# The front of a vision-transformer layer on one NeuronCore: the squares' two halves folded by GpSimd, the norm sums cut to one product each, and the hand-written order of the front replaced

## The chip, the cores and the metric

One core of one Trainium2 chip. The time is the device time of one execution in microseconds (us). The engines are TensorE (PE), VectorE (DVE), ScalarE (ACT), GpSimd (POOL) and the queue of SyncE (SP). Each runs its own list of instructions in order, and semaphores tie the lists together.

## The reference

The kernel computes a patch embedding, a gated linear attention and a soft mixture of experts, all in float32 apart from small bias products. 64 images of 37 tokens (2368 tokens) have 256 channels.

```
h  = concat(cls, patches(x) @ W.T + b) + pos_embed                 # 64 x 37 x 256
# attention layer (8 heads of 64)
xn = h / max(|h|, 1e-12) * sqrt(256) * gamma
q, k, v = split(xn @ W_qkv + b_qkv);  a = xn @ W_a + b_a            # a: re, im of each channel
mag, theta = |a|, angle(a)
p  = exp(cumsum(log_sigmoid(mag))) * cos(cumsum(theta))             # over the 37 tokens
q *= scale * p;  k /= max(p, 1e-10)
h  = layernorm(h + ((q @ k.T) masked causally @ v) @ W_out + b_out)
# soft mixture of 64 experts with 32 slots each
logits = h @ phi_w.T + phi_b;  D = softmax over slots;  C = softmax over experts
Y = C @ (tanh(norm(D.T @ h)) @ expert_w + expert_b)
out = layernorm(h + Y)
```

## The kernel before

The program has two parts. The front (up to about 390 us of the profiled span) does the embedding and the attention layer. The back does the experts and is not touched by the change.

The front works on four quarters of the images, q = 0 to 3, with 14, 18, 18 and 14 images. For each quarter and on each engine there is a small function per step, and the work is the same list of steps for every quarter:

- POOL copies the loaded image rows in patch order (`patch_order`, L464), PE turns them (`turn_patches`, L1234), ACT copies the turned patches from PSUM (`patch_copy`, L535), PE multiplies with the embedding weights (`embed`, L1247) and DVE adds the position (`embed`, L759).
- The norm: ACT squares h (`norm_square`, L542), PE sums the squares over the 256 channels with a matrix of ones (`norm_sum`, L1260), DVE takes a maximum (`norm_max`, L767), ACT takes logarithm and exponential (L547, L552), DVE refines and scales (`norm_refine`, L773 to L775, `norm_scale`, L782), ACT puts the result in token order (`token_order`, L558).
- The gates, in two halves h of the 37 tokens: PE `gate` (L1278), ACT `gate_copy` (L575), then a chain of ACT and DVE steps on the planes of the quarter. On DVE these are `gate_square` (L788, L792), `gate_max` (L796), `gate_flag` (L800), `gate_sum` (L804), `phasor_plane` (L810) and `phasor_both` (L816).
- The scan over the tokens on DVE: for each token t = 1 to 36 a product (`scan_products`, L834) and a sum (`scan_sums`, L841) that needs it. `scan(q, t)` is the two in a row.
- The inverse of the real part, per half: DVE `inverse_clamp` (L849), ACT logarithm and exponential (L610, L614), DVE `inverse_rest` (L853), `inverse_step` (L857).
- Queries and keys: 16 blocks a quarter, u = 16q to 16q+15. PE `query` (L1295) writes one of two PSUM banks, DVE `project` (L874) empties it. `query(u)` waits for `project(u - 2)`.
- The attention in 22 groups of three images: `scores` (L1320), DVE `mask_half` (L897), `values` (L1307, L1309), `attended` (L1334), `out_product` (L1344 to L1349), DVE `out_stats` (L905 to L911), POOL `out_rstd` (L469), DVE `out_norm` (L917). `out_product` has one PSUM bank, so the next one waits for `out_norm` of the group before. The scores of a quarter's first group wait for all its 16 projects.
- Near the end DVE folds a bias into phi_w in four steps (`fold_phi`, L884) and PE turns it (`turn_phi`, L1359). Then PE turns the stored h (`turn_h1`, L1365) and the logits of the back begin (L1450).

Every engine's list for the front is written out by hand as a sequence of calls; nothing reorders it. PSUM banks, the two query buffers and the planes of quarters q and q+2, which share their place, are guarded by semaphores. The norm sum of the kernel before reads both channel halves:

```
for a in range(2):
    for k in range(KD):
        at = nsq_at + k * T * BS[q] + a * n
        ins = t_.matmul(PS[:, 6 + a, 0:n], ones, arena[:, at:at + n], start=k == 0, stop=k == KD - 1)
```

Of the kernel before, what the change touches and what calls it, by code (L numbers as in the profile page):

```python
# [6 lines left out]
def vit_tower_kernel(nc, x, tok_w, tok_b, cls_token, pos_embed, gamma, w_qkv, b_qkv, w_a, b_a,  # L7
# [8 lines left out]
    T = pos_embed.shape[1]  # L16
# [12 lines left out]
    BS = [14, 18, 18, 14]  # L29
# [24 lines left out]
    with ctx:  # L54
# [199 lines left out]
        c_im = sem("c_im")  # L254
# [180 lines left out]
        def _(pool):  # L435
# [22 lines left out]
            def patch_order(q):  # L458
                xp = SIDE * BS[q]
                for kc in range(KC):  # L460
                    pool.wait_ge(d_x[kc // 2], 16 * (q + 1))
                    need(pool, xt_tr, 2 * KC * (q - 1) + 2 * kc + 2 if q else 0)
                    src = xnat[0:xp, kc // 2, 8 * (kc % 2):8 * (kc % 2) + 8].rearrange("p i (w j) -> p w i j", j=PATCH)
                    g_.tensor_copy(xord[0:xp, kc].rearrange("p w (i j) -> p w i j", j=PATCH), src).then_inc(x_ord, 1)  # L464
# [6 lines left out]
            for q in range(XQ):  # L471
                patch_order(q)
            for g in range(NG):
                out_rstd(g)
# [45 lines left out]
        def _(act):  # L520
# [120 lines left out]
            patch_copy(0, 10); patch_copy(1, 0); patch_copy(1, 1); norm_square(0)  # L641
            for u in range(2, 6):
                patch_copy(1, u)
            norm_log(0); patch_copy(1, 6); patch_copy(1, 7); norm_exp(0)
            for u in range(8, 12):
                patch_copy(1, u)
# [3 lines left out]
            gate_squares(0, 0); gate_log(0, 0); gate_copy(0, 1, 0); patch_copy(2, 1); patch_copy(2, 2); gate_mag(0, 0)  # L650
            gate_exp(0, 0); gate_log1p(0, 0); patch_copy(2, 3); patch_copy(2, 4); gate_copy(0, 1, 1); patch_copy(2, 5)
            patch_copy(2, 6); gate_scale(0, 0); patch_copy(2, 7); patch_copy(2, 8); norm_square(1); patch_copy(2, 9)
            patch_copy(2, 10); gate_copy(0, 1, 2); patch_copy(2, 11); norm_log(1); gate_copy(0, 1, 3); norm_exp(1)
            gate_squares(0, 1); patch_copy(3, 0); patch_copy(3, 1); gate_log(0, 1); patch_copy(3, 2); patch_copy(3, 3)
            gate_mag(0, 1); token_order(1); patch_copy(3, 4); patch_copy(3, 5); gate_exp(0, 1); gate_log1p(0, 1)
            patch_copy(3, 6); patch_copy(3, 7); norm_square(2); gate_scale(0, 1)
            for u in range(8, 12):
                patch_copy(3, u)
            gate_copy(1, 0, 0); norm_log(2); norm_exp(2); gate_copy(1, 0, 1); token_order(2); inverse_log(0, 0)
            gate_copy(1, 0, 2); inverse_exp(0, 0); norm_square(3); gate_copy(1, 0, 3); gate_squares(1, 0)  # L660
            gate_copy(1, 1, 0); norm_log(3); norm_exp(3); gate_copy(1, 1, 1); gate_log(1, 0); gate_copy(1, 1, 2)
            gate_mag(1, 0); gate_exp(1, 0); gate_copy(1, 1, 3); gate_log1p(1, 0); gate_squares(1, 1); gate_scale(1, 0)
            token_order(3); inverse_log(0, 1); inverse_exp(0, 1); gate_log(1, 1); gate_copy(2, 0, 0); gate_mag(1, 1)
            gate_copy(2, 0, 1); gate_exp(1, 1); gate_log1p(1, 1); gate_copy(2, 0, 2); gate_scale(1, 1)
            gate_copy(2, 0, 3); gate_squares(2, 0); gate_copy(2, 1, 0); gate_copy(2, 1, 1); gate_log(2, 0)
            gate_copy(2, 1, 2); gate_mag(2, 0); gate_copy(2, 1, 3); gate_exp(2, 0); gate_squares(2, 1); value_copy(0)
            inverse_log(1, 0); attended_copy(0); inverse_exp(1, 0); value_copy(1); gate_log1p(2, 0); gate_log(2, 1)
            value_copy(2); value_copy(3); attended_copy(1); gate_scale(2, 0); value_copy(4); attended_copy(2)
            gate_mag(2, 1); gate_exp(2, 1); attended_copy(3); gate_log1p(2, 1); inverse_log(1, 1); attended_copy(4)
            inverse_exp(1, 1); gate_scale(2, 1)  # L670
            for c in range(4):
                gate_copy(3, 0, c)
            gate_squares(3, 0); gate_copy(3, 1, 0); gate_copy(3, 1, 1); gate_log(3, 0); gate_copy(3, 1, 2)
            gate_mag(3, 0); gate_copy(3, 1, 3); gate_exp(3, 0); gate_squares(3, 1); gate_log1p(3, 0); value_copy(5)
            value_copy(6); gate_scale(3, 0); attended_copy(5); value_copy(7); attended_copy(6); inverse_log(2, 0)
            inverse_exp(2, 0); attended_copy(7)
            for i in range(8, 11):
                value_copy(i)
            gate_log(3, 1); attended_copy(8); value_copy(11); gate_mag(3, 1); gate_exp(3, 1); gate_log1p(3, 1)
# [58 lines left out]
        def _(dve):  # L738
# [208 lines left out]
            for t in range(8, 11):  # L947
                scan(0, t)
# [5 lines left out]
            for t in range(21, 25):  # L954
                scan(0, t)
# [15 lines left out]
            for t in range(13, 20):  # L971
                scan(1, t)
# [17 lines left out]
            for t in range(7, 10):  # L990
                scan(2, t)
# [213 lines left out]
        def _(pe):  # L1205
# [169 lines left out]
            for u in range(4):  # L1375
                turn_patches(1, u)
# [207 lines left out]
```

## Time and profile before

| | |
|---|---|
| median of 3 runs | 895.16 us (894.12 to 896.0) |
| the profiled execution's own time | 894.34 us |
| its span, first to last instruction | 892.6 us |
| around the span | 1.74 us |
| PE busy | 835.2 us (94%) |
| DVE busy | 692.5 us (78%) |
| ACT busy | 323.8 us (36%) |
| POOL busy | 219.4 us (25%) |
| granted TensorE clock, mean | 0.985 |

The span is what the trace covers; the profiled execution took 1.74 us more than it. The trace's times count from the span's start. A float32 product appears as two matmul rows in the trace, a transposition as one.

### The profile page before, as it was taken

The numbers are of one execution on the slowest core, as the hardware profiler recorded it, in microseconds if no ns is written. First come the engines' busy times: TensorE is split into PE (matmuls) and PEld (weight loads), VectorE is DVE, ScalarE is ACT, GpSimd is POOL, SyncE is SP. The second block draws the span as 40 slices with busy tenths as digits, with TensorE's granted clock in tenths as the row PEclk, the third lists the DMA queues.
The fourth block names the chain that finished last, engine by engine and source line by source line (L and its number), as shares of the span: only waits on it lengthen the run. The fifth ranks groups of instructions, "written<-read, shape, count | busy, mean of one in ns | idle before, by whom it ended". The sixth has DMA issues, their size and how long they took to land. (4 is left out here: it accounts for less than half of the span.)

```text
span 892.6 us, 11294 instructions
## 1 busy us (share of the span) xinstructions
PE 835.2 (94%) x4192; PEld 589.0 (66%) x4192; DVE 692.5 (78%) x1192; ACT 323.8 (36%) x494; POOL 219.4 (25%) x165
## 2 busy tenths in 40 slices
PE   6899998897999999988999998999998899998997
PEld 5777765555766766744666664666665488887886
DVE  1449999999999998417999898999998755666652
ACT  2466684824643121333233222433332512212210
POOL 4311000001001000001322322222224355556551
PEclk9999999999999999979999999999999999999999
DMA  7600020000000030312445531143535634334300
GB/s 216 170 19 1 1 94 1 1 1 11 12 9 11 16 105 17 99 41 93 161 147 164 139 121 48 72 161 122 194 136 187 234 113 151 107 110 150 113 18 15
DMA packets 45976, 79.93 MB, mean 90 GB/s; under 512 B 6098, under 2 KB 34274, under 8 KB 45922
## 3 DMA queue, kind: packets, MB, share of 16 engines
q1 hardware_dynamic: 45922, 79.21, 27.2%
q8 instruction: 34, 0.56, 0.3%
q14 instruction: 20, 0.16, 0.1%
HBM read 54.43 MB, written 24.77 MB: 89 GB/s over the span
## 5 line engine op out<-in xcount | busy, mean ns | idle before, releaser
L1450 PE MATMUL PS<-arena 128*128 128x512 f32 x304 | 144.7, 611 | 7.5 <-DVE arena L1059 5.1
L1462 PE MATMUL PS<-arena 128*128 128x256 f32 x608 | 141.0, 381 | 0.0
L1462 PEld LDWEIGHTS PS<-arena 128*128 128x128 f32 x608 | 113.7, 189 | 34.3 <-issue 20.3
L1503 PE MATMUL PS<-arena 128*128 128x256 f32 x608 | 134.7, 378 | 0.0
L483 POOL TENSOR_TENSOR arena<-arena 128x1024 f32<-128x1024 f32 x38 | 72.3, 1902 | 213.0 <-DVE arena L1066 213.0
L1503 PEld LDWEIGHTS PS<-arena 128*128 128x128 f32 x608 | 113.5, 189 | 15.9
L497 POOL TENSOR_TENSOR arena<-arena 128x1024 f32<-128x1024 f32 x38 | 91.0, 2416 | 74.2 <-DVE arena L1141 70.7
L695 ACT ACTIVATE arena<-arena 128x1024 f32<-128x1024 f32 x38 | 40.2, 1059 | 177.3 <-DVE arena L1072 177.3
L1450 PEld LDWEIGHTS PS<-arena 128*128 128x128 f32 x304 | 57.5, 194 | 64.0 <-issue 52.7
L716 ACT ACTIVATE arena<-PS 128x512 f32<-128x512 f32 x76 | 40.3, 599 | 137.1 <-PE PS L1494 137.1
L469 POOL TENSOR_TENSOR arena<-arena 111x1 f32<-111x1 f32 (+1 forms) x22 | 15.9, 721 | 300.4 <-DVE arena L911 300.4
L1295 PE MATMUL PS<-arena 128*128 128x266 f32 (+3 forms) x256 | 73.1, 428 | 8.4 <-DVE arena L874 8.4
L1049 DVE TENSOR_REDUCE arena<-PS 128x16 f32<-128x512 f32 x76 | 49.5, 666 | 27.3 <-PE PS L1450 27.3
L1278 PE MATMUL PS<-arena 128*128 128x266 f32 (+3 forms) x256 | 68.7, 416 | 1.9 <-ACT arena L575 1.5
L1295 PEld LDWEIGHTS PS<-arena 128*128 128x128 f32 x256 | 47.3, 192 | 32.3 <-DVE arena L874 13.0
L1134 DVE TENSOR_REDUCE arena<-arena 128x64 f32<-128x2048 f32 x18 | 67.0, 3722 | 0.8 <-DMA arena<-lg_scratch 0.8
L834 DVE TENSOR_TENSOR arena<-arena 128x224 f32<-128x224 f32 (+1 forms) x144 | 61.1, 424 | 1.8
L1278 PEld LDWEIGHTS PS<-arena 128*128 128x128 f32 x256 | 48.3, 195 | 17.5 <-ACT arena L575 3.7
L1185 DVE TENSOR_TENSOR arena<-PS,arena 128x256 f32<-128x256 f32 x19 | 8.1, 425 | 65.4 <-PE PS L1503 65.4
L1247 PE MATMUL PS<-arena 128*128 128x252 f32 (+1 forms) x192 | 51.7, 424 | 1.5 <-ACT arena L535 1.5
L1494 PE MATMUL PS<-arena 128*128 128x128 f32 x304 | 39.1, 276 | 11.9 <-POOL arena L497 11.3
L874 DVE SCALAR_TENSOR_TENSOR arena<-PS,arena 128x266 f32<-128x266 f32 (+3 forms) x64 | 45.8, 735 | 4.5 <-PE PS L1295 4.0
(137 smaller groups left out, 1264.3 us busy)
## 6 DMA issues: line engine op xcount, KB each, us to landing
lg_scratch<-arena SPq DMA_DIRECT2D x38, 512.0 KB, 3.0
arena<-lg_scratch SPq DMA_DIRECT2D x19, 1024.0 KB, 5.4
arena<-in_L_ffn_expert_w_dram SPq DMA_DIRECT2D x32, 512.0 KB, 5.5
arena<-in_x_dram SPq DMA_DIRECT2D x6, 648.0 KB
arena<-in_x_dram SPq DMA_DIRECT2D x6, 504.0 KB
out_dram<-arena SPq DMA_DIRECT2D x18, 128.0 KB, 1.8
h_scratch<-arena SPq DMA_DIRECT2D x20, 111.0 KB
arena<-in_L_ffn_phi_w_dram SPq DMA_DIRECT2D x1, 2048.0 KB, 9.6
```

The lines of the kernel that those rows point to most:

```text
L483: g_.tensor_tensor(dn[n % 2].rearrange("p (n s) -> p n s", s=SL), dl[n % 3].rearrange("p (n s) -> p n s", s=SL), ssum[n % 2].unsqueeze(2). ...
L497: g_.tensor_tensor(part, part, weight[t % 2][:, h].unsqueeze(1).to_broadcast([NP, HE, SL]), ALU.mult).then_inc(f_cn, 1)
L834: v.tensor_tensor(four, last, by, ALU.mult).then_inc(sc_step, 1)
L874: v.scalar_tensor_tensor(dst, PS[:, 2 + u % 2, 0:(t1 - t0) * b].rearrange("p (t b) -> p t b", b=b), bq[:, s, c:c + 1], chunk(q, 1 - s, c)[ ...
L1049: v.tensor_reduce(smx[:, s * part:(s + 1) * part], lg[:, s * part:(s + 1) * part], AX.X, ALU.max).then_inc(m_max, 1)
L1134: v.tensor_reduce(part_sum[par], lc[t % LB].rearrange("p (h n s) -> p h s n", h=2, s=SL), AX.X, ALU.add).then_inc(f_sum, 1)
L1247: ins = t_.matmul(PS[:, 4 + j % 2, 0:n], tokWT[:, kc, e * NP:(e + 1) * NP], patchT(q)[:, kc, half * PH:(half + 1) * PH, :].rearrange("p w ...
L1278: ins = t_.matmul(PS[:, u % 2, 0:(t1 - t0) * b], wa[:, k, c * 2 * NP + p:(c + 1) * 2 * NP:2], half_of(q, k, h), start=k == 0, stop=k == KD ...
L1295: ins = t_.matmul(PS[:, 2 + u % 2, 0:(t1 - t0) * b], wqkv[:, k, at:at + NP], half_of(q, k, h), start=k == 0, stop=k == KD - 1)
L1450: ins = t_.matmul(bank, h1T[:, t, k], phiT[:, k, cols], start=k == 0, stop=k == KD - 1)
L1462: ins = t_.matmul(PS[:, 4 + b, (j % 2) * D:(j % 2 + 1) * D], dn[n % 2][:, j * NP:(j + 1) * NP], h1[:, t, :], start=False, stop=False, skip ...
L1503: ins = t_.matmul(PS[:, 6 + t % 2, 0:D], ct[t % 2][:, s], yt[:, s], start=s == 0, stop=s == SC - 1)
```

## The change

It has two parts.

First, GpSimd gets four new instructions, `norm_fold(q)`: it adds the two channel halves of the squares of a quarter (518 or 666 columns), and `norm_sum` on PE then needs two products in place of four. `norm_sum(q)` waits for `norm_fold(q)`, which waits for ACT's `norm_square(q)`. On POOL `norm_fold(0)` stands behind `patch_order(2, 0)`, the other three behind the last `patch_order`.

Second, the call sequences of PE, ACT and DVE for the whole front are replaced. Apart from the norm sums each engine makes the same calls as before, in another order.

```diff
+            def norm_fold(q):
+                n = T * BS[q]
+                pool.wait_ge(n_sq, q + 1)
+                one, two = arena[:, nsq_at:nsq_at + n], arena[:, nsq_at + n:nsq_at + 2 * n]
+                g_.tensor_tensor(one, one, two, ALU.add).then_inc(n_fold, 1)
+
+            for kc in range(6):
+                patch_order(0, kc)
+            for kc in range(6):
+                patch_order(1, kc)
+            patch_order(2, 0); norm_fold(0)
+            for kc in range(1, 6):
+                patch_order(2, kc)
+            for kc in range(6):
+                patch_order(3, kc)
+            for i in range(1, 4):
+                norm_fold(i)
...
             def norm_sum(q):
                 n = T * BS[q] // 2
                 pe.wait_ge(s_const, 5)
-                pe.wait_ge(n_sq, q + 1)
+                pe.wait_ge(n_fold, q + 1)
                 need(pe, n_mx, q)
                 for a in range(2):
-                    for k in range(KD):
-                        at = nsq_at + k * T * BS[q] + a * n
-                        ins = t_.matmul(PS[:, 6 + a, 0:n], ones, arena[:, at:at + n], start=k == 0, stop=k == KD - 1)
+                    at = nsq_at + a * n
+                    ins = t_.matmul(PS[:, 6 + a, 0:n], ones, arena[:, at:at + n], start=True, stop=True)
                 ins.then_inc(n_mm, 1)
```

Of the call sequences, ACT's first part and the PE list from `query(58)` on:

```diff
-            gate_squares(0, 0); gate_log(0, 0); gate_copy(0, 1, 0); patch_copy(2, 1); patch_copy(2, 2); gate_mag(0, 0)
-            gate_exp(0, 0); gate_log1p(0, 0); patch_copy(2, 3); patch_copy(2, 4); gate_copy(0, 1, 1); patch_copy(2, 5)
+            patch_copy(2, 1); gate_squares(0, 0); gate_copy(0, 1, 0); patch_copy(2, 2); patch_copy(2, 3)
+            gate_log(0, 0); patch_copy(2, 4); gate_mag(0, 0); gate_copy(0, 1, 1); gate_exp(0, 0); patch_copy(2, 5)
+            gate_log1p(0, 0)
...
-            for u in range(58, 64):
-                query(u)
-            out_product(16); scores(17); turn_phi(0); turn_phi(1); scores(18); attended(17); turn_phi(2); scores(19)
+            query(58); query(59); values(20); query(60); query(61); out_product(15); query(62); query(63); values(21)
+            scores(17); out_product(16); scores(18); attended(17); turn_phi(0); scores(19); attended(18)
```

PE's list at its start, before: turns of the patches of quarter 0 and 1 (columns 84 and 108), the norm sum of quarter 0 (L1260), `embed(1, 0)`, the four gates of the first half, `embed(1, 1)`, one gate of the second half. The count is that of the instructions in the program.

```order
L1247 MATMUL PS<-arena 128x252 x24
L1234 MATMUL PS<-arena 128x108 x12
L1260 MATMUL PS<-arena 128x259 x4
L1234 MATMUL PS<-arena 128x108 x27
L1247 MATMUL PS<-arena 128x324 x6
L1278 MATMUL PS<-arena 128x266 x16
L1247 MATMUL PS<-arena 128x324 x6
L1278 MATMUL PS<-arena 128x252 x4
```

The same place of PE's list now (L1262 is `turn_patches`, L1275 `embed`, L1287 `norm_sum`, L1305 `gate`):

```order
L1275 MATMUL PS<-arena 128x252 x24
L1262 MATMUL PS<-arena 128x108 x15
L1287 MATMUL PS<-arena 128x259 x2
L1262 MATMUL PS<-arena 128x108 x24
L1275 MATMUL PS<-arena 128x324 x6
L1305 MATMUL PS<-arena 128x266 x16
L1262 MATMUL PS<-arena 128x108 x6
L1305 MATMUL PS<-arena 128x252 x4
L1262 MATMUL PS<-arena 128x108 x3
L1275 MATMUL PS<-arena 128x324 x6
```

The norm sum has half the products and stands one turn later, and `embed(1, 1)` has moved behind two turns, the first gate of the second half and one more turn.

DVE's list around the blocks 27 to 31 of quarter 1, before: `project` (L874, columns 18x18), `inverse_step` (L857), then the second half of quarter 2's gates, `gate_sum` (L804), `phasor_plane` (L810) and `phasor_both` (L816), between and behind the projects.

```order
L874 SCALAR_TENSOR_TENSOR arena<-PS,arena 128x18x18
L857 SCALAR_TENSOR_TENSOR arena<-arena 128x1296
L834 TENSOR_TENSOR arena<-arena 128x288
L874 SCALAR_TENSOR_TENSOR arena<-PS,arena 128x18x18 x2
L841 TENSOR_TENSOR arena<-arena 128x2x72
L911 TENSOR_SCALAR arena<-arena 111x1
L804 SCALAR_TENSOR_TENSOR arena<-arena 128x1296
L874 SCALAR_TENSOR_TENSOR arena<-PS,arena 128x18x18 x2
L834 TENSOR_TENSOR arena<-arena 128x288
L810 SCALAR_TENSOR_TENSOR arena<-arena 128x1296
L841 TENSOR_TENSOR arena<-arena 128x2x72
L816 SCALAR_TENSOR_TENSOR arena<-arena 128x2x1296
```

DVE's list now, where `project(24)` and `project(25)` stand (L835 is `phasor_plane`, L841 `phasor_both`, L859 `scan_products`, L866 `scan_sums`, L874 `inverse_clamp`, L899 `project`, L930 to L936 `out_stats`):

```order
L835 SCALAR_TENSOR_TENSOR arena<-arena 128x1296
L866 TENSOR_TENSOR arena<-arena 128x2x72
L841 SCALAR_TENSOR_TENSOR arena<-arena 128x2x1296
L859 TENSOR_TENSOR arena<-arena 128x288
L930 BN_STATS arena<-PS 111x6
L866 TENSOR_TENSOR arena<-arena 128x2x72
L933 BN_AGGR arena<-arena 111x2
L874 TENSOR_SCALAR arena<-arena 128x1296
L859 TENSOR_TENSOR arena<-arena 128x288
L899 SCALAR_TENSOR_TENSOR arena<-PS,arena 128x18x18 x2
```

The three gate steps of half (2, 1), which stood behind `project(29)`, stand ahead of `project(24)` now; `gate_sum(2, 1)` is eleven rows further up.

POOL's list, now (L463 is `patch_order`, L474 `norm_fold`, L468 `out_rstd`); before, the copies stood in three rows (x6, x12, x6) with nothing between them:

```order
L463 COPY arena<-arena 84x768 x6
L463 COPY arena<-arena 108x768 x7
L474 TENSOR_TENSOR arena<-arena 128x518
L463 COPY arena<-arena 108x768 x5
L463 COPY arena<-arena 84x768 x6
L474 TENSOR_TENSOR arena<-arena 128x666 x2
L474 TENSOR_TENSOR arena<-arena 128x518
L468 TENSOR_TENSOR arena<-arena 111x1 x4
```

The first fold stands behind one copy of quarter 2, the others behind the last copy of quarter 3.

## Rows read from the trace of the kernel before

**Rows 1.** Busy time by stretch of the front: us, busy (instructions) of each engine, clock

```profile
0.00:70.00 70.00, 59.70 (x283) 47.34 (x284) 25.13 (x39) 31.64 (x59) 22.96 (x38) 1.00 0.47 129
70.00:134.00 64.00, 62.59 (x272) 46.47 (x270) 61.97 (x124) 45.89 (x63) 1.26 (x2) 1.00 0.10 34
134.00:222.00 88.00, 75.81 (x385) 48.08 (x384) 84.53 (x151) 43.75 (x52) 3.58 (x3) 0.96 0.01 3
222.00:355.00 133.00, 132.53 (x824) 90.73 (x823) 123.58 (x281) 45.15 (x65) 8.98 (x13) 1.00 0.09 28
```

**Rows 2.** What PE waited for, 134 to 222 us: us in total, times, longest

```profile
PE PS L1295 <- DVE arena L874: 7.3, 6, 3.0
```

**Rows 3.** PE's timeline: start, us, instruction, [idle before <-releaser]

```profile
218.39 2.45 PE L1295 MATMUL PS<-arena 128*128 128x324 f32 x8 [1.02 <-DVE arena L874]
221.39 1.39 PE L1295 MATMUL PS<-arena 128*128 128x342 f32 x4 [0.56 <-DVE arena L874]
...
351.92 2.99 PE L1295 MATMUL PS<-arena 128*128 128x252 f32 x12 [0.47 <-DVE arena L874]
...
359.48 1.03 PE L1320 MATMUL PS<-arena 64*111 64x111 f32 x16 [0.30 <-DVE arena L897]
...
379.30 0.29 PE L1344 MATMUL PS<-arena 65*111 65x256 bf16 x1 [0.97 <-DVE arena L917]
...
384.54 2.86 PE L1349 MATMUL PS<-arena 128*74 128x256 f32 x8
```

**Rows 4.** What DVE waited for, 69.7 to 218 us

```profile
DVE arena L874 <- PE PS L1295: 1.4, 1, 1.4
DVE arena L905 <- PE PS L1349: 0.6, 1, 0.6
DVE arena L792 <- ACT arena L583: 0.4, 1, 0.4
```

**Rows 5.** DVE's timeline

```profile
35.35 0.70 DVE L767 TENSOR_SCALAR arena<-PS 128x518 f32<-128x518 f32 x1 [3.43 <-PE PS L1260]
...
51.69 1.27 DVE L788 SCALAR_TENSOR_TENSOR arena<-arena 128x1064 f32<-128x1064 f32 x1 [7.53 <-ACT arena L575]
...
69.72 0.93 DVE L834 TENSOR_TENSOR arena<-arena 128x224 f32<-128x224 f32 x1
...
72.84 0.39 DVE L834 TENSOR_TENSOR arena<-arena 128x224 f32<-128x224 f32 x1
73.27 0.28 DVE L841 TENSOR_TENSOR arena<-arena 128x112 f32<-128x112 f32 x1
...
104.70 0.39 DVE L834 TENSOR_TENSOR arena<-arena 128x224 f32<-128x224 f32 x1
105.01 0.71 DVE L849 TENSOR_SCALAR arena<-arena 128x1064 f32<-128x1064 f32 x1
...
217.57 1.38 DVE L874 SCALAR_TENSOR_TENSOR arena<-PS,arena 128x324 f32<-128x324 f32 x2
...
219.04 1.51 DVE L804 SCALAR_TENSOR_TENSOR arena<-arena 128x1296 f32<-128x1296 f32 x1
...
223.68 2.87 DVE L816 SCALAR_TENSOR_TENSOR arena<-arena 128x2592 f32<-128x2592 f32 x1
```

**Rows 6.** PE's and ACT's timeline at the start

```profile
33.32 1.99 PE L1260 MATMUL PS<-arena 128*128 128x259 f32 x8 [0.53 <-ACT arena L542]
...
59.68 1.09 ACT L602 ACTIVATE arena<-arena 128x1064 f32<-128x1064 f32 x1
```

**Rows 7.** POOL's timeline

```profile
33.43 1.66 POOL L464 COPY arena<-arena 108x768 f32<-108x768 f32 x2 [7.05 <-DMA arena<-in_x_dram]
...
68.79 1.61 POOL L464 COPY arena<-arena 84x768 f32<-84x768 f32 x1 [1.42 <-PE PS L1234]
71.82 0.86 POOL L464 COPY arena<-arena 84x768 f32<-84x768 f32 x1 [1.42 <-PE PS L1234]
```

**Rows 8.** POOL's costliest group: busy, mean ns of one

```profile
L483 POOL TENSOR_TENSOR arena<-arena 128x1024 f32<-128x1024 f32 x38 | 72.3, 1902 | 213.0 <-DVE arena L1066 213.0
```

More of the change, by code:

```diff
@@ L674, in _ @@
[L674 to L679, printed above, removed]
-            gate_scale(3, 1); attended_copy(9); value_copy(12); attended_copy(10); inverse_log(2, 1); value_copy(13)
@@ L686, in _ @@
+            attended_copy(20)
+            for j in range(3, 7):
+                phi_copy(j)
             attended_copy(21); phi_copy(7)
@@ new lines, in _ @@
+            embed(1, 1); gate_sum(0, 0); embed(1, 2); phasor_plane(0, 0); phasor_both(0, 0); embed(1, 3); scan(0, 1)
+            scan(0, 2); gate_square(0, 1); embed(2, 0); scan_products(0, 3); norm_max(1); scan_sums(0, 3)
+            gate_max(0, 1); scan_products(0, 4); gate_flag(0, 1); scan_sums(0, 4); scan_products(0, 5); embed(2, 1)
+            norm_refine(1); scan_sums(0, 5); norm_scale(1, 0); scan_products(0, 6); embed(2, 2); scan_sums(0, 6)
+            norm_scale(1, 1); scan_products(0, 7); gate_sum(0, 1); scan_sums(0, 7); embed(2, 3); scan_products(0, 8)
@@ L1398, in _ @@
                 query(u)
-            scores(0); gate(2, 0, 1); scores(1); gate(2, 0, 2); scores(2); query(17); gate(2, 0, 3)
-            for c in range(4):
+            scores(0)
+            for c in range(1, 4):
+                gate(2, 0, c)
+            gate(2, 1, 0); scores(1); query(17)
+            for c in range(1, 4):
                 gate(2, 1, c)
-            values(0); values(1); attended(0); values(2); scores(3); attended(1); values(3); out_product(0); scores(4)
-            values(4); attended(2); query(18); query(19); gate(3, 0, 0)
@@ L1404, in _ @@
-            for u in range(20, 26):
+            scores(2); values(0); values(1); attended(0); values(2); scores(3); attended(1); values(3); values(4)
+            scores(4); out_product(0); query(18); query(19); gate(3, 0, 0); query(20); attended(2)
+            for u in range(21, 26):
                 query(u)
             out_product(1); attended(3); out_product(2); attended(4)
-            for u in range(26, 33):
+            for u in range(26, 32):
                 query(u)
-            scores(5)
+            out_product(3)
@@ L1433, in _ @@
-            attended(20); scores(21); turn_phi(5); turn_phi(6); out_product(19); attended(21); turn_phi(7)
+            gate(3, 1, 0); scores(5); out_product(4)
+            for c in range(1, 4):
+                gate(3, 1, c)
+            scores(6); values(5); values(6); scores(7); attended(5); values(7); attended(6); scores(8); out_product(5)
+            query(32); scores(9); query(33); attended(7); values(8); values(9); scores(10); out_product(6)
+            attended(8); values(10); query(34); query(35); values(11); query(36); query(37); out_product(7); query(38)
```

325 lines of the change are left out of this document (163 added, 162 removed).

## Prediction

> **What bounds the kernel now.** I read the busy time by stretches first, since the mean over the span hides that the front has two different limits [rows 1]. From 70 to 134 us both engines are full: PE is busy 62.59 of 64 us and DVE 61.97. From 134 to 222 us DVE is full (84.53 of 88) and PE is not (75.81). From 222 to 355 us PE is full (132.53 of 133). So DVE sets the pace up to about 222 us, and PE from there on.
>
> The waits say the same. Between 134 and 222 us PE waited 7.3 us for `project` (L874) alone [rows 2]. The last of these waits stand in front of `query(30)` at 218.39 us and `query(32)` at 221.39 [rows 3]. After that PE waits for nobody until 351 us. The moment at which PE starts `query(30)` is therefore the hinge: what PE still has to do then, plus the few waits of the tail, is when the front ends. The end is the last product of `out_product(21)`, whose row runs from 384.54 to 387.40 us [rows 3]; the back begins behind it. Nothing in the back is changed, so I carry a shift of that moment through one to one.
>
> `query(30)` waits for `project(28)`, which DVE starts at 217.57 [rows 5]. From the first scan product at 69.72 that is 147.85 us, of which DVE waited 2.4 in the three waits listed and 0.3 in a shorter one [rows 4, 5]. The remaining 145.2 us are work.
>
> **The change part by part.**
>
> *The norm sums.* `norm_sum(0)` takes 1.99 us on PE [rows 6]; with half its products it takes about 1.0. Over four quarters that takes some 4 us from PE. All four stand before `query(30)`, where PE has more than 10 us of waits to spare, so at the end this is worth nothing. Only the latency counts. POOL's new instruction is not in the trace. The nearest row is the 1024-column product of the back, 1.90 us [rows 8], so by columns 518 cost 0.96 and 666 cost 1.24 us; nothing at all is the bound below and 1.9 the bound above, and I take 1.0 for fold 0. It stands behind `patch_order(2, 0)`, and that copy cannot start before 33.43, when its image data has landed, one of two in 1.66 us [rows 7]. So the fold runs from 34.3 to 35.3, the shortened norm sum to 36.3. Now the sum is done at 35.31 and `norm_max(0)` starts at 35.35 [rows 5, 6]. That is 0.95 later, of which one patch copy fewer between ACT's logarithm and exponential gives 0.4 back. The turns of quarter 1 also wait behind the sum, so `embed(1, 0)` and the first gates come 0.9 to 1.1 later, and `gate_square(0, 0)`, which waits for the last gate copy, at about 52.5 where it was 51.69 [rows 5].
>
> *The order at the start.* `embed(1, 1)` now stands behind `gate(0, 1, 0)`, and on ACT a patch copy and a gate copy that need PE behind that embed stand ahead of `gate_mag` and `gate_exp` of (0, 0). Following the lists, PE's embed ends at 57.7, the second of the copies is served at 60.5, and `gate_log1p(0, 0)` ends at 63.0, against 60.77 now [rows 6]. `phasor_both(0, 0)` still ends about where it did, since `embed(1, 3)` was moved behind it; but that embed has to wait for PE until 69.8 and takes DVE 1.2 us. So the scan starts at 71.0 in place of 69.72: **+1.3**. Bounds: 0 if the copies are served sooner, 2.3 if not.
>
> *The order on DVE up to project(28).* I compared which calls stand ahead of it in the two lists. Nearly all are the same. Added are `gate_sum`, `phasor_plane` and `phasor_both` of (2, 1), which stood behind it: 1.51, another 1.51 of the same shape, and 2.87 [rows 5]. Taken away is one scan product. Start to start, with the overlap of neighbours, that makes **+5.3**. Against it, a scan product that is followed at once by its own sum holds DVE for 0.43 us, and one with another step between for 0.31 [rows 5]. There are 56 such dependent neighbours up to that point in place of 62: 6 times 0.12 is **-0.7**.
>
> *DVE's waits up to there.* They were 2.7 us. In the new lists PE reaches `embed(3, 2)`, `embed(3, 3)` and `query(0)` about 2 us later against DVE than before, which by the sums of work along both lists makes some 2.6 us of waits by 121 us; later ACT's steps of (2, 1) are just in time. The folds 2 and 3 fall where DVE is full. The trace shows what POOL does to DVE there: the copies of 68.79 and 71.82 end at 70.40 and 72.68, and DVE's product at 69.72 takes 0.93 us where a later one takes 0.39 [rows 5, 7]. So a fold can hold DVE for its own length, 1.2 us, but most of that falls into time in which DVE would wait for PE. I take 3.5 us in all, **+0.8**; bounds 0 and 7.5 (all folds in full and another 1 us where PE's clock drops). The Trainium skill ("SBUF — State Buffer", "SBUF: two separate sides") says that GpSimd and a VectorE instruction with two SBUF inputs take the port pair exclusively, for the whole instruction; by that rule, and with the trace agreeing, the folds would add up to 3.5 us to DVE instead of about 1, and the sum would come out 2.5 us higher.
>
> `query(30)` then starts at 218.39 + 1.3 + 5.3 - 0.7 + 0.8 = 225.1, which is **+6.7**.
>
> *PE from there on.* The set of calls behind `query(30)` is the same in both lists, so PE has the same work. Some waits go. The 0.56 in front of `query(32)` goes, since `out_product(3)` and gates stand there now; the 0.47 and 0.30 of 351.92 and 359.48 are filled, because `values(19)` to `values(21)` were moved between the last queries; the 0.97 at 379.30 is filled by two turns of phi moved behind `out_product(17)` [rows 3]. With 0.2 for a shorter one that is **-2.5**. What stays is the chain of `out_product`, statistics and `out_norm` of the last groups, since there is one bank for it. DVE has 5 us less work left at `query(30)` than it had, so it stays ahead of PE.
>
> The end of the front moves by +6.7 - 2.5 = +4.2. The profiled execution took 894.34 us (892.6 of span and 1.74 around it), 0.8 below the median of the three runs; the sum is made against it: 894.34 + 4.2 = 898.5, and as likeliest I give **898.5 us**.
>
> **The rivals.** A measurement of this kernel tells a difference from none from about 0.2%, or 1.8 us.
>
> *The hinge moves less (no change).* If the start is level and DVE never waits, `query(30)` moves by 5.3 - 0.7 - 2.7 = +1.9, and with the 2.5 recovered the end is at -0.6: 893.8 us. For it speaks that PE has waits to spare in the first half; against it that PE is 2 us later at the start. Anywhere between this and half my shift is "no change", 893.4 to 897.0. Chance 0.23.
>
> *PE's clock (faster).* The last product of the front takes 2.86 us where its fellows take 1.90, because the granted clock fell to half behind the pauses of the tail [rows 3]. If the filled waits keep it at full in the tail and in the first logits, 1 to 3 us come back there. It decides only if the hinge moves by less than 2 us as well: 893.8 - 2.7 = 891.1 us. Chance 0.13.
>
> *The pause before the projects grows (slower still).* PE is done with `attended(4)` some 5 us before `project(24)` comes, since three gate steps stand ahead of it. If the clock halves there, a query takes 2.2 in place of 1.1 us, and with all folds in full on DVE the hinge moves by 4 more: 902.5 us. Chance 0.2.
>
> *PE is not rigid.* If `gate(3, ...)` and `scores(5)` gain from the early phasor of (2, 1), PE would use it; but they wait for `project(31)`, which is late too. I give this no chance of its own.
>
> **How the numbers follow.** My case has 0.44, slower still 0.2, no change 0.23, faster 0.13. Low end 893.6, near the case without waits; high end 903.0, the case of growing pauses. Slower by over 0.2% takes my case and the one above it, 0.64; within 0.2%, 0.23; faster, 0.13.
>
> **What would show it.** `norm_max(0)` starts near 36.3 and the first scan product near 71.0. `project(28)` starts near 224.3 and `query(30)` near 225.1, with longer waits of PE for `project` before. Behind it PE has no waits up to `scores(17)`. The last product of `out_product(21)` ends 4 us later, and the back has its old length. I am wrong if `query(30)` starts before 222, or if PE's busy time between it and the end has fallen.

## The result, and the profile after

The changed kernel takes 903.0 us (median of 4 runs, 898.21 to 905.5) where the kernel before takes 895.12 (894.12 to 896.0). The ratio is 1.0096, with a 95% interval of 1.0074 to 1.0119. It is slower, as forecast, but by 8 us and not by 3 to 4. Measured again on three chips the ratio was 1.0087, 1.0099 and 1.0081. The mean of the four, 1.0091, is +8.1 us.

The profiled execution of after took 898.21 us (span 896.5), which is 3.9 above that of before and nearly my number. It is the shortest of its four runs. The busy time by stretch, in the columns of [rows 1]:

```profile
0.00:70.00 70.00, 57.77 (x275) 45.86 (x276) 25.06 (x36) 30.57 (x58) 25.19 (x39) 1.00 0.46 129
70.00:134.00 64.00, 62.00 (x269) 45.95 (x266) 60.80 (x119) 43.77 (x59) 6.34 (x4) 1.00 0.09 34
134.00:222.00 88.00, 68.93 (x356) 45.26 (x356) 85.31 (x148) 47.28 (x55) 3.40 (x3) 0.88 0.01 3
222.00:355.00 133.00, 132.29 (x810) 90.29 (x810) 123.78 (x280) 45.49 (x66) 12.13 (x13) 0.99 0.09 27
```

From 134 to 222 us PE is busy 68.93 us where it was 75.81, and its granted clock is 0.88 where it was 0.96. In each of the other stretches the busy times of PE and DVE differ by at most 2 us from those before. What PE waited for in that stretch (before [rows 2]):

```profile
PE PS L1322 <- DVE arena L899: 15.8, 4, 7.9
```

`query` (L1322) waits 15.8 us for `project` (L899), where it waited 7.3 before. PE's timeline at the places of [rows 3]:

```profile
220.50 7.09 PE L1322 MATMUL PS<-arena 128*128 128x324 f32 x16 [4.41 <-DVE arena L899]
228.30 2.45 PE L1322 MATMUL PS<-arena 128*128 128x324 f32 x8 [0.71 <-DVE arena L899]
...
391.12 1.90 PE L1376 MATMUL PS<-arena 128*74 128x256 f32 x8
```

`query(30)` starts at 228.30, 9.9 us later than before. I had said 6.7. The last product of the front starts 6.6 us later. Ahead of `query(30)`, queries 26 to 29 stand behind a pause of 4.41 us and take 7.09 us for 16 rows, where eight of the same shape take 2.45 just behind them. The granted clock was 0.50 from 220.5 to 225 us and 0.92 from there to 228, so about half of them ran at the lower of the two clocks (1.2 GHz). DVE and POOL (before [rows 5, 7]):

```profile
36.88 0.70 DVE L792 TENSOR_SCALAR arena<-PS 128x518 f32<-128x518 f32 x1 [4.51 <-PE PS L1287]
...
71.51 0.38 DVE L859 TENSOR_TENSOR arena<-arena 128x224 f32<-128x224 f32 x1
...
91.04 2.25 DVE L841 SCALAR_TENSOR_TENSOR arena<-arena 128x2016 f32<-128x2016 f32 x1
93.21 1.55 DVE L859 TENSOR_TENSOR arena<-arena 128x224 f32<-128x224 f32 x1
```

```profile
33.66 0.86 POOL L463 COPY arena<-arena 108x768 f32<-108x768 f32 x1 [7.28 <-DMA arena<-in_x_dram]
34.49 1.10 POOL L474 TENSOR_TENSOR arena<-arena 128x518 f32<-128x518 f32 x1
...
91.50 3.02 POOL L474 TENSOR_TENSOR arena<-arena 128x666 f32<-128x666 f32 x1 [16.06 <-ACT arena L556]
```

The first scan product is at 71.51 (I had said 71.0), `project(28)` at 227.47 (224.3). A fold of 518 columns takes 1.10 us. The fold of quarter 2 began at 91.50 and took 3.02, because it first stood behind DVE's `phasor_both` (91.04 to 93.29). Then DVE's scan product, which takes 0.38 elsewhere, took 1.55, as it stood behind the fold (to 94.52). Each engine holds the other up.

Of the two signs of being wrong that I had named, one came true: PE's busy time from `query(30)` to the end of the front fell from 164.2 to 162.2 us.

### The profile page after: what moved, and what is told of

Its sections match the earlier page's. It is cut to its first block, busy times and chain, and to the rows that moved or that the text cites. A ratio compares the mean times of both kernels' runs of the same rounds, so it can differ in the third digit from the quotient of the medians.

```text
span 896.5 us, 11266 instructions
## 1 busy us (share of the span) xinstructions
PE 830.1 (93%) x4176; PEld 588.1 (66%) x4176; DVE 697.1 (78%) x1192; ACT 325.4 (36%) x494; POOL 230.0 (26%) x169
## 4 chain that ended last, share of the span: by engine, by line
PE 73%; DVE 11%; POOL 6%; issue 3%; DMA 3%; SPq 2%; ACT 2%; POOLq 0%; DVEq 0%
PE PS L1488 15%; PE PS L1476 14%; PE PS L1305 7%; PE PS L1529 7%; PE PS L1322 7%; POOL arena L511 5%; PE PS L1336 4%; DVE arena L1162 4%; PE PS L1275 4%; PE PS L1376 4%; PE PS L1347 2%; PE PS L1361 2%; DMA arena<-in_x_dram 2%; PE PS L1520 1%; PE PS L1510 1%
## 5 line engine op out<-in xcount | busy, mean ns | idle before, releaser
L1476 PE MATMUL PS<-arena 128*128 128x512 f32 x304 | 142.6, 604 | 7.5 <-DVE arena L1087 5.1
L1322 PE MATMUL PS<-arena 128*128 128x266 f32 (+3 forms) x256 | 76.9, 445 | 17.1 <-DVE arena L899 17.1
L468 POOL TENSOR_TENSOR arena<-arena 111x1 f32<-111x1 f32 (+1 forms) x22 | 19.4, 880 | 259.3 <-DVE arena L936 259.3
L1322 PEld LDWEIGHTS PS<-arena 128*128 128x128 f32 x256 | 50.4, 203 | 39.5 <-DVE arena L899 20.5
L1305 PE MATMUL PS<-arena 128*128 128x266 f32 (+3 forms) x256 | 67.6, 415 | 1.3 <-ACT arena L589 0.7
L859 DVE TENSOR_TENSOR arena<-arena 128x224 f32<-128x224 f32 (+1 forms) x144 | 62.2, 432 | 2.0
L1305 PEld LDWEIGHTS PS<-arena 128*128 128x128 f32 x256 | 48.3, 195 | 16.3 <-ACT arena L589 1.5
L1275 PE MATMUL PS<-arena 128*128 128x252 f32 (+1 forms) x192 | 51.9, 425 | 1.2 <-ACT arena L549 1.2
L899 DVE SCALAR_TENSOR_TENSOR arena<-PS,arena 128x266 f32<-128x266 f32 (+3 forms) x64 | 46.0, 735 | 4.3 <-PE PS L1322 3.9
```

Source lines behind the costliest of these rows:

```text
L859: v.tensor_tensor(four, last, by, ALU.mult).then_inc(sc_step, 1)
L1275: ins = t_.matmul(PS[:, 4 + j % 2, 0:n], tokWT[:, kc, e * NP:(e + 1) * NP], patchT(q)[:, kc, half * PH:(half + 1) * PH, :].rearrange("p w ...
L1305: ins = t_.matmul(PS[:, u % 2, 0:(t1 - t0) * b], wa[:, k, c * 2 * NP + p:(c + 1) * 2 * NP:2], half_of(q, k, h), start=k == 0, stop=k == KD ...
L1322: ins = t_.matmul(PS[:, 2 + u % 2, 0:(t1 - t0) * b], wqkv[:, k, at:at + NP], half_of(q, k, h), start=k == 0, stop=k == KD - 1)
L1476: ins = t_.matmul(bank, h1T[:, t, k], phiT[:, k, cols], start=k == 0, stop=k == KD - 1)
```

## The experiments

All times are medians; "before" was run on the same chip beside each kernel, and stood at 892.78, 891.7, 892.83, 893.85 and 893.19 us in the five groups.

### The change again, and its halves

**again**: the changed kernel as it is.

> The changed kernel as it is, once more. Theory A (the extra time over the sum is TensorE's clock, and it differs from one execution to the next): runs spread over several us, at least 898 to 904, and each follows its mean granted clock, 898 us at 0.982 and 905 at 0.972; the kernel before spreads over less than 2.5 us. Theory B (the 898.21 us of the profiled execution was only a lucky time, the cost is fixed work that my sum lacks): runs bunch near 903 whatever the clock, and the new trace has query(30) later than 228.3 us at the same granted clock.

901.05 us (898.98 to 901.64), 1.0087 [1.0068, 1.0105]. `query(30)` is no later than in the first trace. But the runs do not follow their mean clock (900.48 at 0.968, 901.64 at 0.980), and the kernel before spread over 5 us (890.8 to 895.87) and not under 2.5, so theory A is not shown in this form.

**fold_only**: orders of before, with the fold and short sums.

```
+            patch_order(2, 0); norm_fold(0)
...
+            norm_fold(1); patch_order(3, 5); norm_fold(2); norm_fold(3)
...
-                        ins = t_.matmul(..., start=k == 0, stop=k == KD - 1)
+                    ins = t_.matmul(..., start=True, stop=True)
```

> The orders of before, with the fold on POOL and norm sums of two products (fold 1 stands before the last patch copy of POOL). Theory A (the fold is nearly free, its cost is about 1 us at the start and some blocking of DVE): +0.5 to +2 us, 895.6 to 897. Rival (most of the measured +8 is the fold: port sharing with DVE's scan and a later start): +5 or more, 900 us and above.

902.29 us, 1.0099 [1.0071, 1.0127]: the rival. The fold, with the sums that wait for it, costs as much in the old order as the whole change. In its trace the first scan product is at 72.71, `norm_max(1)`, early in the old order, waits until 77.41 (before 71.44) and `project(28)` is at 227.12. POOL and DVE of fold_only at the fold of quarter 2:

```profile
98.71 1.36 POOL L474 TENSOR_TENSOR arena<-arena 128x666 f32<-128x666 f32 x1 [19.81 <-ACT arena L555]
```

```profile
98.05 0.27 DVE L854 TENSOR_TENSOR arena<-arena 128x112 f32<-128x112 f32 x1
98.35 0.39 DVE L847 TENSOR_TENSOR arena<-arena 128x224 f32<-128x224 f32 x1
98.78 1.42 DVE L854 TENSOR_TENSOR arena<-arena 128x112 f32<-128x112 f32 x1
```

A scan sum of 0.27 us takes 1.42 beside the fold: it ends when the fold has ended. Here DVE pays the fold's whole length. From the first scan product to `project(28)` DVE's work is 148.6 us where it was 145.2, which is 3.4 for three folds of 3.9 us, and its waits are 5.8 for 2.7.

**order_only**: orders of after, four products and no fold.

```
-                pe.wait_ge(n_fold, q + 1)
+                pe.wait_ge(n_sq, q + 1)
```

> The orders of after, with no fold and norm sums of four products as before. Theory A (the order moves the hinge query(30) by 6 to 9 us and lowers PE's clock): +6 us or more over before, 901 to 903, and within 2 us of after. Rival (the fold carries the loss): within 2 us of before, 894 to 897.

902.64 us, 1.0102 [1.0077, 1.0126]: as theory A has it, but it isn't proof of it, as fold_only costs as much. The halves do not add up (9.5 and 9.9 against 8.3 together): the new order belongs to the fold. With four products DVE waits 9.0 us up to `project(28)` where after waits 4.3. But one number can be read here. Without waits (those over 0.12 us) DVE works 150.0 us between the first scan product and `project(28)`, against 151.6 in after and 145.2 before. The order is worth +4.8 (I had 5.3 - 0.7 = 4.6), and the folds +1.6. And the start is late without any fold: the first scan product is at 72.93, with a granted clock of 0.93 from 20 to 45 us.

### Parts of the order and of the fold

**late_gates**: three gate steps put back behind the projects.

```
 DVE  -gate_sum(2, 1) behind scan_products(1, 32); -phasor_plane(2, 1), phasor_both(2, 1) around scan_sums(1, 35)
      +gate_sum(2, 1) behind project(29); +phasor_plane(2, 1), phasor_both(2, 1) behind project(31)
 ACT  gate_scale(2, 1) from ahead of attended_copy(4) to behind inverse_exp(1, 1)
```

> After, with gate_sum, phasor_plane and phasor_both of (2, 1) put back behind project(28), project(29) and project(31) on DVE, and gate_scale(2, 1) behind inverse_exp(1, 1) on ACT. Theory A (these three steps are the +5.3 term, and with the clock that halves in the pause ahead of them more): query(30) starts 5 to 7 us earlier, near 222, and the time falls by 4 to 8 us, to 895 to 899. Rival (PE is bound by something else there, or the steps are only moved to a place where they cost as much): within 1.5 us of after, 901.5 or more.

900.59 us, 1.0076 [1.0053, 1.01], against 1.0087 for after on the same chip: no gain that can be told. Its trace, the longest of its runs (896.96 to 904.62), has the first scan product at 75.75. Behind that `project(28)` comes after 154.6 us, in after after 156.0. DVE has 5 us less work but waits 8.1 us, for `out_product` above all.

**folds_two**: no fold for quarters 2 and 3, whose sums have four products.

```
-            for i in range(1, 4):
-                norm_fold(i)
+            norm_fold(1)
```

> After, with the folds of quarters 2 and 3 left out (their norm sums are of four products again). Theory A (those two folds block DVE for 1.2 and 0.5 us, as POOL and DVE share the way to SBUF): DVE's work between the first scan product and project(28) falls from 151.6 to about 150.0 us, and the time by 1 to 2 us, to 899 to 900. Rival (what the folds take from DVE lies in time it would have waited; PE's longer norm sums give it back): within 1 us of after.

903.96 us, 1.0135 [1.0102, 1.0168]. DVE's work did fall from 151.6 to 150.3 us, so the blocking is real. But DVE then waits 7.6 us and not 4.3, since PE's sums are longer. The rival's mechanism decided, and by more than it said: the ratio lies above the four of after (1.0081 to 1.0099), though no after was run beside it.

**fold_first**: fold 0 ahead of the copy that waits for image data.

```
-            patch_order(2, 0); norm_fold(0)
+            norm_fold(0); patch_order(2, 0)
```

> After, with norm_fold(0) ahead of patch_order(2, 0) on POOL. Theory A (fold 0 waits behind a copy whose image data lands anywhere between 33.2 and 35.2 us, and PE stands still behind it): the fold starts near 33.4 us in each execution, norm_max(0) near 35.8, the first scan product at 70 to 71 and never at 75; the median falls by 1 to 3 us, to 898 to 900. Rival (the start's delay is hidden behind the gates' chain of ACT and PE): no change, 900.5 or more.

899.34 us, 1.0087 [1.0065, 1.0108]. First scan product at 71.24. Among after's own ratios (1.0081 to 1.0099) that shows nothing by itself; the three kernels side by side below do.

**filler**: idle products in PE's pauses.

```
+            def keep_busy(times):
+                for _ in range(times):
+                    t_.matmul(PS[:, 4, 0:342], wqkv[:, 0, 0:NP], half_of(1, 0, 0), start=True, stop=True)
...
+            pe.wait_ge(h0_cp, 4 * XQ)
+            keep_busy(11)     # ahead of query(10); 4 ahead of out_product(2), 6 of query(26), 3 of out_product(21)
```

> After, with idle products put into PE's pauses: 11 ahead of query(10), 4 ahead of out_product(2), 6 ahead of query(26), 3 ahead of out_product(21), each writing a PSUM bank that nobody reads. Theory A (the pauses make the granted clock fall, and the half clock behind them lengthens queries 26 to 29 and what follows): the granted clock stays at 1.00 from 134 to 236 us, queries 26 to 29 take 4.6 us and not 7.1, query(30) starts 1 to 2 us earlier, the median falls by 1.5 to 4 us, to 897 to 899.5, and the runs lie closer together. Rival (the half clock lies in time in which PE waits for DVE anyway): within 1 us of after, 900 to 902.

901.84 us, 1.0114 [1.0088, 1.014]: the rival, for the time. The granted clock from 134 to 236 us rose from 0.88 to 0.97, and `project(28)` came 1.2 us sooner behind the first scan product (154.8 for 156.0). That is all the lower clock was worth there. The first scan product was at 75.67 in this trace, 4.2 later than in the first trace of after, and so this execution was no shorter.

**tail_on_before**: before, with the late part of after's lists, each engine cut at another point.

> The kernel before with the tail's order of after: PE's list behind out_product(13), ACT's behind value_copy(18), DVE's behind scan_sums(2, 36); no fold. Theory A (the tail of the new order recovers PE's waits, about 2.5 us by my sum): 1.5 to 3 us faster than before, 889.5 to 891. Rival (the waits of the tail were only moved there, and what was recovered in after's trace came from elsewhere, DVE being ahead): within 1 us of before, 892 to 894.

906.04 us, 1.0164 [1.0138, 1.019]. This one was badly cut: DVE's list changes over at 285 us and PE's near 345, so the two serve each other out of turn in between, where PE waited 5.7 and 4.3 us. It says nothing about the tail.

### The start

**again2**: after once more.

> The changed kernel once more, beside the three below. Theory C (the extra time over the sum has two sources: the profiled execution of before carried 10.2 us of half clock behind the front, which most of its executions do not, and the start of after has two courses, the first scan product at 71 us or, where fold 0 comes late and the clock falls, at 75.7): median about 8 us over before, single runs between 898 and 905, a trace with the first scan product at either 71 or 75.7 us and project(28) 155.9 us behind it in both cases. Rival (the spread comes from another place): a slow run whose scan starts at 71 us.

902.33 us, 1.0099 [1.0078, 1.012]. Its profiled execution, 902.79 us, is one of the longer ones, and it has the late start: POOL's fold, PE's norm sum, DVE's first scan product.

```profile
34.76 1.10 POOL L474 TENSOR_TENSOR arena<-arena 128x518 f32<-128x518 f32 x1
```

```profile
32.78 0.80 PE L1262 MATMUL PS<-arena 108*128 108x108 f32 x6 [1.18 <-issue]
36.00 2.07 PE L1287 MATMUL PS<-arena 128*128 128x259 f32 x4 [2.42 <-POOL arena L474]
```

```profile
74.35 0.38 DVE L859 TENSOR_TENSOR arena<-arena 128x224 f32<-128x224 f32 x1
```

PE stands 2.42 us for the fold (1.02 in the first trace). Then its two products (four rows) take 2.07 us where they took 1.11, and the turns and the embed behind them are slow too: the granted clock from 20 to 45 us is 0.80, in the first trace 1.00. `project(28)` is 155.7 us behind the first scan product, as ever. So the late start goes straight through.

**filler_fold_first**: fold_first and filler together.

> After, with norm_fold(0) ahead of patch_order(2, 0) and with the idle products of the filler kernel. Theory C (fold 0 is early in each execution, and the clock stays up in the pauses): the first scan product at 71 to 72 us, project(28) 154.8 us behind it, median 1.5 to 3.5 us below again2. Rival (the start's late course has nothing to do with the fold's place): a spread like again2's and a median within 1 us of it.

898.66 us, 1.0062 [1.0044, 1.008], 3.7 below again2 on the same chip. First scan product at 70.62, `project(28)` 154.4 behind it.

**again3, fold_first2, fold_later**: three places of fold 0, side by side. fold_later has it behind `patch_order(2, 1)`.

```
-            patch_order(2, 0); norm_fold(0)
+            patch_order(2, 0); patch_order(2, 1); norm_fold(0)
```

> The changed kernel, as the measure for the three below: 8 to 10 us over before, runs between 898 and 905.

> The kernel fold_first again, beside again3. Theory C (the late course of the start is caused by fold 0 standing behind the copy that waits for image data): the trace has the first scan product at 70 to 71.5 us, the median is 1.5 to 3 us below again3. Rival (the late course comes by itself): within 1 us of again3, and a first scan product at 74 or later can occur.

> After, with norm_fold(0) one patch copy later, behind patch_order(2, 1): the fold starts 0.85 us later. Theory C: PE's pause ahead of norm_sum(0) is longer in each execution, so the clock falls to half there each time, the first scan product never stands before 74 us, and the median is 1.5 us or more above again3. Rival (only the delay counts, not the clock): 0.8 us above, with the first scan product at 72.3.

| | fold 0 | norm_max(0) | first scan product | us | ratio |
|---|---|---|---|---|---|
| fold_first2 | 32.41 | 35.06 | 72.40 | 899.37 | 1.0063 [1.0043, 1.0082] |
| again3 | 33.90 | 36.30 | 72.47 | 901.69 | 1.0081 [1.0062, 1.01] |
| fold_later | 35.23 | 38.58 | 74.95 | 903.27 | 1.0098 [1.0077, 1.0119] |

The medians step by 2.3 and 1.6 us with the fold's place, as theory C said; the intervals of neighbours overlap, those of the ends barely do. The traces also show that it is not the whole story. The one of fold_first2, the longest of its six runs, has no wait of PE for the fold, and yet the clock fell to 0.80 from 20 to 45 us, which put the scan at 72.40. PE had stood 1.72 us ahead of the turn before the norm sum there, where it stands 1.0 in most of the others. The place of the fold moves the start; when the clock falls there is not decided by it alone.

### Both of before's ends, and the clock

**late_gates_mended**: late_gates, fold_first and the idle products.

> late_gates with norm_fold(0) ahead of patch_order(2, 0) and with the idle products. Theory C: the first scan product at 70.6 to 71.5 us, DVE no longer waits 3.1 us for out_product(2), so project(28) stands 151 to 152.5 us behind it (154.4 with the three steps ahead), near 222.5. What the end gains is less, since the three steps then stand ahead of the gates that need them: 895 to 898. Rival (they cost nothing ahead of project(28), as DVE would wait there anyway): project(28) 154 us or more behind the first scan product.

898.92 us, 1.0061 [1.0043, 1.0078], the same as filler_fold_first (1.0062). First scan product at 70.48, `project(28)` only 153.8 behind it, 0.55 less than with the steps ahead, which by the numbers is nearer to the rival. DVE's waits from 200 to 225 us, and PE's and DVE's timelines (L1397 is the idle product):

```profile
DVE arena L930 <- PE PS L1376: 3.1, 2, 1.9
DVE arena L899 <- PE PS L1322: 1.6, 1, 1.6
```

```profile
215.18 3.73 PE L1397 MATMUL PS<-arena 128*128 128x342 f32 x12
218.76 3.49 PE L1322 MATMUL PS<-arena 128*128 128x324 f32 x12
...
216.41 1.41 DVE L899 SCALAR_TENSOR_TENSOR arena<-PS,arena 128x324 f32<-128x324 f32 x2
```

`out_stats` (L930) waits for `out_product`. Of this, 1.7 us is one `out_product` still at the lower clock, and some 0.6 the idle products in front of the next. The wait for `project` comes from the idle products too: `project(24)`, which frees the bank of `query(26)`, ended at 217.20, but `query(26)` stood behind them until 218.76. Without them `project(28)` would have stood near 152.3 us (an estimate: 153.8 less 1.5), within the range of theory C, so at this point the run cannot tell the two apart. The end it can tell: from `project(28)` to the end of the front it takes 168.5 us (so does late_gates), where after and filler_fold_first take about 165.5. The three steps behind `project(28)` lose there 3.0 us, at least as much as they can have gained ahead of it.

**second_half**: before up to `project(39)`, orders of after behind, cut near 290 us.

> The kernel before up to project(39), with the orders of after behind it (PE from query(40), ACT from attended_copy(10), DVE from the first scan product of quarter 3); no fold. Theory C (the order of the tail recovers the PE waits of 0.47, 0.30 and 0.97 us, which I took as part of 2.5): 1 to 2.5 us below before, 0 to 2 us if the clock falls behind the new tail. Rival (the waits only move): within 1 us of before or above.

894.19 us, 1.0011 [0.9997, 1.0026]: the rival. From `project(28)` to the end of the front it takes 171.1 us (before 169.8, after 165.6). The tail's order alone recovers nothing. That it needs the middle of after, where DVE has run ahead, is my reading; head_before, below, agrees with it.

**head_before** has the orders of before up to `scan_sums(1, 17)` and those of after behind it; **head_after** is the reverse, with the folds. Both lists have the same calls up to there.

> Orders of before up to scan_sums(1, 17) on DVE, values(0) on PE and value_copy(0) on ACT, those of after behind; no fold. Theory D (the loss lies in the head: a later and unsteady start, folds that block DVE; the middle's 4.4 us at project(28) come back in the tail but for 1 us): first scan product at 69.7, scan_products(1, 18) at 171.7, project(28) 50.3 us behind that, the end of the front 165.6 us behind project(28), at 387.6; time within 1.5 us of before. Rival (the three gate steps and the order of the projects cost their 4 to 5 us to the end): 3.5 us or more above before.

> The reverse: POOL's folds and the orders of after up to scan_sums(1, 17) on DVE, values(0) on PE and gate_exp(2, 0) on ACT, those of before behind. Theory D: scan_products(1, 18) at 177 to 180 us, project(28) 45.9 behind, the end of the front 168.9 behind that; the time is 6 us or more above before, 899 to 901, close to after. Rival (as above): 2 to 4 us above before.

head_before: 897.91 us, 1.0061 [1.0038, 1.0083]. head_after: 901.57 us, 1.0099 [1.0077, 1.0121]. The head of after alone costs 8.4 us, as much as the whole change. The rest of after alone costs 4.7, but 3.0 of these exist only at the seam. DVE waited there for a square (L782 is `gate_square`) as it does in neither kernel:

```profile
DVE arena L782 <- ACT arena L585: 3.0, 1, 3.0
```

That leaves 1.7, if the wait counts in full: between theory D's 1.5 and the rival's 3.5, nearer to D. The traces show how it comes about, in us:

| | before | after | head_before | head_after |
|---|---|---|---|---|
| first scan product | 69.7 | 71.5 | 69.4 | 73.0 |
| from there to `scan_sums(1, 17)` | 101.6 | 103.9 | 101.6 | 103.9 |
| from there to `project(28)` | 46.2 | 52.1 | 54.8, with the 3.0 | 46.0 |
| from there to the end of the front | 169.8 | 165.6 | 165.5 | 170.5 |

Each part behaves as in the kernel that it comes from. The middle costs 5.8 us, of which 4.3 are given back later; my theory had 4.4 for it, as it counted from `scan_products(1, 18)` and so left out `gate_square(2, 1)`, which after has just ahead of that. The head costs 3.3 at the start and 2.3 behind it in the trace of head_after, 5.6 of the 8.4 us of its median. That trace is the shortest of its six runs; where the rest lies is not shown.

**before_filler**: before, with idle products ahead of `query(10)` (4), `out_product(2)` (3) and `out_product(21)` (3).

> The kernel before, with idle products in its pauses: 4 ahead of query(10), 3 ahead of out_product(2), 3 ahead of out_product(21). Theory C (where its clock falls behind the pause of the tail, 3.5 to 4.5 us are lost, in fewer than half of its executions): no run at 894 or more, median 0 to 2 us below before, and no half clock between 384 and 403 us in the trace. Rival (the idle products delay the real ones, or the clock falls all the same): 0.5 to 3 us above before.

891.22 us (888.16 to 893.65, 12 runs) against 892.83 (23 runs), 0.9982 [0.9967, 0.9997]: just faster, and no run at 894 or more. In its trace `project(28)` is 146.2 us behind the first scan product (before 147.85), but it is 146.45 in second_half too, which has no idle products, so that part is not shown to be theirs. Its PE timeline at the end of the front:

```profile
383.08 1.90 PE L1349 MATMUL PS<-arena 128*74 128x256 f32 x8
...
393.87 8.70 PE L1463 MATMUL PS<-arena 128*128 128x512 f32 x16 [0.72 <-ACT arena L638]
```

The last product takes 1.90 and not 2.86 [rows 3], but the first logits take 8.70, between the 9.88 of before's profiled execution and the 7.14 of after's. The clock still fell, only later and for less: it was 0.50 from 392 to 396 us, so the half clock that theory C wanted gone is still there. It is the fastest kernel of this study.

## Why the prediction was right or wrong

It was right in the sign and too low by 4.5 us (3.5 against the mean of the four medians of after). Four traces of after exist (898.21, 898.98, 902.79, 901.58 us), so each term can be set against their mean. The mean first scan product is at 72.35, `project(28)` 155.75 us behind it, the end of the front 166.2 behind that.

| term | predicted | measured |
|---|---|---|
| first scan product | +1.3 | +2.6 (1.3 to 4.6) |
| from there to `project(28)` | +5.4 | +7.9 |
| from there to the end of the front | -2.5 | -3.6 |
| behind the front | 0 | -0.8 |
| sum, against the profiled 894.34 | +4.2 | +6.1 |

The four add up to 900.4, which is the mean of the four profiled executions. The other 2 us are in the base. On the four chips the medians of before have the mean 893.6 and those of after 902.0. So before's profiled execution is 0.7 above its own, and after's four are 1.6 below theirs. I made the sum against one profiled execution, and nothing shows more than chance in these 2 us.

**The start, +1.3 with a bound of 2.3, failed.** It measured +2.6, up to 4.6. I placed `norm_fold(0)` by one trace, behind a copy whose image data had landed at 33.43. In the eight traces that have this start it begins between 33.9 and 36.0, with the data, and the first scan product lies between 71.05 and 75.75. In the four of them in which PE stands 2.0 us or more for the fold, the granted clock from 36 to 45 us was 0.50 to 0.61, just ahead of the first embed and gates; in the four in which it stands about 1 us or less it was 0.81 to 1.00. So 0.3 us more (again2) became 2.8 at the first scan product, 1.5 more (late_gates) 4.2. I had looked for this in the pause ahead of the projects and not at the start. The three places of the fold, and head_after, show that the head is where the loss is. It is not the fold alone: order_only, without one, started its scan at 72.93. When exactly the clock falls there is not settled.

**The waits and folds of DVE, +0.8, were mis-sized.** They are +3.1: waits of 4.2 us in place of 2.7, and 1.6 us of scan steps held up by two of the folds (order_only against after; folds_two has 1.3). I had taken 3.5 for waits and folds together; they come to 5.8. Fold 1 fell almost wholly into a wait, as said. The Trainium skill ("SBUF — State Buffer", "SBUF: two separate sides") has the exclusive port pair. The traces agree with it, with 1.55 us for a product of 0.38 and 1.42 for a sum of 0.27. The 2.5 us that I had worked out from it, all folds in full, did not come in after, where the folds cost 1.6; in fold_only they came nearly in full, with 3.4.

**The order up to `project(28)`, +5.3 and -0.7, was right as work**: 4.8 in order_only. As a loss at the end it was not: moving the three steps back returned 0.55 to 1.4 us at `project(28)` (the lower figure with idle products in the way) and nothing at the end, and head_before gives back in the tail all but about 1.7 of what the middle costs. In my sum this part came to +2.1 net of the tail, so its size at the end was about right: the swap of the halves measured 1.5 to 1.7.

**The tail, -2.5**: it came to -3.6. PE's waits behind `query(30)` are 2.3 us shorter than before, near my sum; the rest is PE's busy time, which I had taken as equal (164.2 us before, 162.2, 162.2, 163.8 and 163.1 in the four traces). Of that, the last product takes 1.90 us in two of the four and 2.80 and 3.54 in the others, by the clock, where before's trace has 2.86. I carried that loss of before, and 2.7 us more in its first logits, as if they were fixed. They are not: the logits took 9.88 us before, and 7.14, 9.61, 7.14 and 9.91 in the four traces of after. Of before's 66 runs in the five groups, the 20 at a mean clock of 0.990 or more have a median of 891.2 us, the 27 below 0.986 have 893.9; its profiled execution has 0.985.

**The rivals.** "The pause before the projects grows" gave 902.5 and came nearest. Its clock did halve as described, for about half of queries 26 to 29, but that was worth only 1.2 us, by the idle products. That its number lay near the measured one is in part luck. The folds in full on DVE were the truer half of it. "No change" needed a DVE that never waits, and it waited 4.2 us. "Faster" had its clock right for two of the four traces (first logits of 7.14 us), but the hinge moved by 9.9 us and not by less than 2.

## What to carry to other kernels

A step put behind another that waits for a DMA inherits the spread of that landing; one trace shows one sample of it, and near the start of a critical chain the bound must come from what that landing can do, and from what the tensor engine's clock does when it has to stand still. Reckon a two-input GpSimd instruction at up to its full length on VectorE as well (three folds of together 3.8 to 3.9 us cost 3.4 us in one order and 1.6 in the other). Work moved ahead of a hinge is often given back behind it: cut both orders at a point where they hold the same calls and swap the halves, before naming one step as the cost.

## What the runs showed that I had not expected

- GpSimd and VectorE held each other up in both directions: a fold of 1.36 us took 3.02 when it began beside a VectorE product of two inputs, and the next VectorE step took 1.55 for 0.38.
- Idle products that write a bank nobody reads raised the granted clock of a stretch from 0.88 to 0.97, and made the kernel before 1.6 us faster (0.9982 [0.9967, 0.9997]); in the changed kernel they gave no gain in time that can be told by themselves.
- Neither the pause nor the place of the fold alone told when the clock fell: after a pause of 2.42 us for the fold it fell for the norm sum itself, and in fold_first2, with no wait for the fold, it was at 0.80 in the same stretch.
